# Fused embedding, attention and ternary feed-forward on one core: the engine orders written anew, two query positions in one 32-bit word, value sums of both row halves copied at once

## The chip, the cores and the metric

The kernel runs on 1 core of one Trainium2 chip. The metric is the device time of one launch in microseconds (us), measured on the core; a profiled execution also gives its span, from the first to the last instruction.

## The reference

128 images become 16 patch tokens each, 32 text tokens are appended, and the 48 tokens of 256 features go through one attention block and one quantised linear block. LayerNorm carries no gain in the outer calls.

```python
h = einsum('bnf,of->bno', patches(x), W) + b + pos_emb     # (128, 16, 256), 768 features per patch
h = concatenate([h, txt], axis=1)                          # (128, 48, 256)
# attention: 16 heads of width 16, causal mask; the (48, 768) projection is viewed as (16 heads, 48, 48) and split
x = layernorm(h) @ W_qkv + b_qkv
x = x.reshape(B, 16, 48, 48); q, k, v = split(x, 3, axis=-1)
attn = softmax(einsum('bhse,bhte->bhst', q, k) * 512 ** -0.5 + causal_mask)
h = h + (attn @ v).reshape(B, 48, 256) @ W_out + b_out
# feed-forward: second normalisation, clip to a range set by the largest |xn| of the whole input, ternary weights
xn = layernorm(layernorm(h), eps=1e-3) * gamma + beta
y = clip(xn * 128 / max(abs(xn)), -128, 128) @ clip(round(w / mean(abs(w))), -1, 1)
h = h + y * (max(abs(xn)) * mean(abs(w)) / 128)
```

## The kernel before

The 128 images are taken in 16 groups (`ST`) of 8 images. A group has 384 tokens, 3 row tiles (`R`) of 128 partitions by 256 features, kept in `H`. There is no scheduler: every engine has a queue written by hand, and semaphores order them. `iterations` calls each engine's `*_iteration(s)` for s from -1 to 16; in iteration s three groups are in flight:

- group s + 2 (`emb`): patch embedding, `pe_embed` in two halves (L352), `dve_embed`, `stats1`;
- group s + 1 (`nxt`): first normalisation (`z1`, L605), its turn on TensorE (`pe_norm`), the split of it into two 16-bit parts (`hT`), six projections `pe_project` (L377) with their bias adds (L699) into `qkv`, the split of queries and keys into a high 16-bit part (ScalarE, L482 and L483) and a low one (GpSimd, L561 and L563), and the 32x32 turns of them on VectorE (`dve_turn`, L709), and the turn of the values on TensorE (L390) with its copies into `vT` (L502);
- group s (`cur`): the attention, in 8 units of 16 heads-and-images each. Unit t is: scores (`pe_scores`, L283, 32 small matmuls), scale and mask and row maximum (VectorE, L590 and L594), subtraction of the maximum (GpSimd, L538), exponential (ScalarE, L459), turn of the probabilities (`pe_turn`, L296), copy (ScalarE `PT`, L453), value sums (`pe_values`, L312). After each four units ScalarE copies the two banks of value sums into `OT` (`act_half`, L514, two operations);
- group s - 1 (`prev`): units 6 and 7 as far as they are left, the 32x32 turn `O` of all value sums (L618), the division by the row sum (L620, L627), the turn of the outputs (L406), the output projection for each of three row tiles (`pe_project_out`, L417) with its residual add (`dve_residual`, L692), `stats2`, second normalisation `z2` (L662), its turn (`pe_turn_norm`, L429) and the copy with gain into `XNT` (L527).

In `pe_iteration` the tables `EMBED`, `NORM`, `PROJECT`, `VALUES`, `OUTPUTS`, `PROJECT_OUT` and `NORM2` say at which of the 8 slots, and after which part of it, a stage of another group stands. Both score buffers, the probability buffers and `PT` are double; `psP` (turned probabilities) and `psC` (outputs and second normalisation) are one PSUM bank each. A query word of `qp` (32 bits) carries one 16-bit value and 16 empty bits; a key word of `kp` carries the high and the low part. After the last iteration all engines find the global maximum and run the second linear layer (L968).

## Time and profile before

| | |
|---|---|
| median of 3 runs | 679.46 us (677.69 to 679.52) |
| the profiled execution's own time | 681.56 us |
| its span | 679.7 us |
| TensorE matmul busy | 585.8 us (86%) |
| VectorE busy | 526.4 us (77%) |
| ScalarE busy | 318.0 us (47%) |
| GpSimd busy | 276.9 us (41%) |
| mean granted TensorE clock | 0.93 |

A busy share is of the whole span. The matmul row counts time in which a matmul is in flight, so it says how little TensorE stood still, not how well it was used. The granted clock is a share of full speed: 1.00 is 2.4 GHz, 0.50 is 1.2 GHz.

### The profile page before, as it was taken

The numbers are of one execution on the slowest core, as the hardware profiler recorded it, in microseconds if no ns is written. First come the engines' busy times: TensorE is split into PE (matmuls) and PEld (weight loads), VectorE is DVE, ScalarE is ACT, GpSimd is POOL, SyncE is SP. The second block draws the span as 40 slices with busy tenths as digits, with TensorE's granted clock in tenths as the row PEclk, the third lists the DMA queues.
The fourth block names the chain that finished last, engine by engine and source line by source line (L and its number), as shares of the span: only waits on it lengthen the run. The fifth ranks groups of instructions, "written<-read, shape, count | busy, mean of one in ns | idle before, by whom it ended". The sixth has DMA issues, their size and how long they took to land.

```text
span 679.7 us, 23853 instructions
## 1 busy us (share of the span) xinstructions
PE 585.8 (86%) x10406; PEld 436.8 (64%) x10406; DVE 526.4 (77%) x984; ACT 318.0 (47%) x653; POOL 276.9 (41%) x313
## 2 busy tenths in 40 slices
PE   4479889899998989899899898998989899786497
PEld 3246667676666666667667676766676666665376
DVE  4666778887879796988787888879787978652697
ACT  0234636464555454545546374556564545532121
POOL 0145454545445362635263545444453635320000
PEclk9679999999899999999898999899989979876699
DMA  7301010101010101010100001010000000000044
GB/s 235 89 1 49 11 40 9 43 3 49 2 49 2 49 3 48 3 49 3 48 2 20 32 7 45 2 49 2 25 4 10 2 3 3 3 2 1 0 185 186
DMA packets 11848, 23.29 MB, mean 34 GB/s; under 512 B 2144, under 2 KB 5856, under 8 KB 11744
## 3 DMA queue, kind: packets, MB, share of 16 engines
q1 hardware_dynamic: 11744, 21.77, 9.7%
q8 instruction: 82, 1.34, 0.9%
q14 instruction: 22, 0.18, 0.1%
HBM read 13.37 MB, written 6.29 MB: 29 GB/s over the span
## 4 chain that ended last, share of the span: by engine, by line
PE 41%; DVE 35%; issue 11%; POOL 7%; ACT 3%; DMA 1%; SPq 1%; DVEq 0%; POOLq 0%; ACTq 0%
PE psA L377 6%; PE psA L352 6%; PE psO L312 6%; DVE Sm L590 5%; PE psS L283 5%; DVE qT L709 4%; PE psPC L296 4%; DVE O L618 4%; DVE z L662 4%; DVE kT L709 4%; DVE qkv L699 3%; POOL kp L563 3%; DVE mx L594 3%; PE psPC L417 3%; DVE st L714 3%
## 5 line engine op out<-in xcount | busy, mean ns | idle before, releaser
L538 POOL TENSOR_TENSOR Pr<-Sm,mx 128x384 f32<-128x384 f32 x128 | 109.7, 857 | 259.5 <-DVE mx L594 258.7
L453 ACT ACTIVATE PT<-psPC 128x384 f32<-128x384 f32 x128 | 64.4, 503 | 187.4 <-PE psPC L296 187.0
L590 DVE SCALAR_TENSOR_TENSOR Sm<-psS,small,mask 128x384 f32<-128x384 f32 x128 | 76.3, 596 | 83.2 <-PE psS L283 83.2
L377 PE MATMUL psA<-wq,hT 128*128 128x384 f16 x576 | 112.8, 335 | 19.2 <-DVE qkv L699 16.2
L312 PE MATMUL psO<-PT,vT 48*17 48x48 f32 x4096 | 114.4, 208 | 2.6 <-ACT PT L453 2.5
L312 PEld LDWEIGHTS psO<-PT,vT 48*17 48x17 f32 x4096 | 94.9, 96 | 33.1 <-issue 26.7
L283 PEld LDWEIGHTS psS<-kT,qT 32*48 32x48 f16 x4096 | 65.6, 97 | 42.5 <-issue 39.3
L296 PE MATMUL psPC<-ident,Pr 128*128 128x128 f32 x512 | 87.3, 296 | 0.0
L377 PEld LDWEIGHTS psA<-wq,hT 128*128 128x128 f16 x576 | 50.2, 100 | 54.9 <-DVE qkv L699 18.3
L283 PE MATMUL psS<-kT,qT 32*48 32x48 f16 x4096 | 82.1, 181 | 2.1 <-DVE kT L709 2.1
L594 DVE TENSOR_REDUCE mx<-Sm 128x8 f32<-128x384 f32 x128 | 70.8, 553 | 4.4
L514 ACT ACTIVATE OT<-psO 128x384 f32<-128x384 f32 x64 | 48.5, 865 | 53.5 <-PE psO L312 53.4
L459 ACT ACTIVATE Pr<-Pr 128x384 f32<-128x384 f32 x128 | 66.8, 522 | 11.2 <-POOL Pr L538 10.3
L352 PE MATMUL psA<-tw_sb,xp 128*128 128x256 f32 x192 | 58.7, 453 | 9.0 <-DMA xp<-x_patches 8.9
L296 PEld LDWEIGHTS psPC<-ident,Pr 128*128 128x128 f32 x512 | 59.3, 147 | 11.1 <-issue 0.2
L563 POOL TENSOR_TENSOR kp<-qkv,kp 128x512 f16<-128x512 f32 x48 | 62.0, 1291 | 0.0
L417 PE MATMUL psPC<-wo_sb,z 128*128 128x256 f32 x176 | 50.0, 408 | 7.6 <-DVE H L692 7.6
L699 DVE TENSOR_TENSOR qkv<-psA,bq_sb 128x384 f32<-128x384 f32 x96 | 51.1, 546 | 5.8 <-PE psA L377 5.8
L502 ACT ACTIVATE vT<-psA 48x256 f32<-48x256 f32 x128 | 52.6, 411 | 1.8 <-PE psA L390 0.3
L709 DVE STREAM_TRANSPOSE qT<-qp 128x512 f32<-128x512 f32 x48 | 50.8, 1059 | 3.2 <-POOL kp L563 2.4
L352 PEld LDWEIGHTS psA<-tw_sb,xp 128*128 128x128 f32 x192 | 41.5, 230 | 16.9 <-issue 9.8
L709 DVE STREAM_TRANSPOSE kT<-kp 128x512 f32<-128x512 f32 x48 | 49.6, 1033 | 0.0
(102 smaller groups left out, 762.0 us busy)
## 6 DMA issues: line engine op xcount, KB each, us to landing
xp<-x_patches SPq DMA_DIRECT2D x16, 384.0 KB, 4.0
out<-H SPq DMA_DIRECT2D x16, 384.0 KB, 2.3
H<-txt_whole SPq DMA_DIRECT2D x16, 240.0 KB
H<-emb SPq DMA_DIRECT2D x32, 40.0 KB
tw_sb<-tok_w SPq DMA_DIRECT2D x1, 768.0 KB, 5.0
O<-w_qkv SPq DMA_DIRECT2D x1, 768.0 KB, 6.9
H<-emb SPq DMA_DIRECT2D x16, 48.0 KB
bq_sb<-b_qkv SPq DMA_DIRECT2D x1, 384.0 KB, 8.0
```

The lines of the kernel that those rows point to most:

```text
L283: mm = nc.tensor.matmul(psS[t % 2][64 * v:64 * v + S, slot, 0:S], qT16[par][32 * c:32 * c + 32, g * S:(g + 1) * S, 1], kT16[par][32 * c:32 ...
L296: mm = nc.tensor.transpose(psP[:, k, :], Pr[un % 2][:, 2 * k:2 * k + 2, :].rearrange("p a b -> p (a b)"), ident[:])
L312: mm = nc.tensor.matmul(psO[hu][32 * c:32 * c + D + 1, (2 * kk + v) * S:(2 * kk + v + 1) * S], vT[up][64 * hu:64 * hu + S, g, :], PT[un % ...
L352: mm = nc.tensor.matmul(A_bank(1 - par, 0)[:, 0:E], xp[par][:, k, :], tw_sb[:, k, :], start=(k == 0), stop=(k == KX - 1))
L377: mm = nc.tensor.matmul(A_bank(par, 3 + 2 * r + ch)[:, 0:384], hT16[:, hw, k, r * P:(r + 1) * P], wq16[:, ww, k, ch * 384:(ch + 1) * 384], ...
L417: mm = nc.tensor.matmul(C_bank(s, 2 + r)[:, 0:E], saT[:, k, r * P:(r + 1) * P], wo_sb[:, k, :], start=(k == 0), stop=(k == KT - 1))
L538: nc.gpsimd.tensor_tensor(Pr[t % 2][:, :, 0:S], Sm[t % 2][:], mx[t % 2][:].unsqueeze(2).to_broadcast([P, SLOTS, S]), ALU.subtract).then_in ...
L563: nc.gpsimd.tensor_tensor(kp16[:, :, :, 0].rearrange("p j (u d) -> p j u d", u=2), rows[:, :, D:2 * D].unsqueeze(2).to_broadcast([P, J, 2, ...
L590: nc.vector.scalar_tensor_tensor(Sm[t % 2][:], psS[t % 2][:, :, 0:S], unscale, mask[:].unsqueeze(1).to_broadcast([P, SLOTS, S]), ALU.mult, ...
L594: nc.vector.tensor_reduce(mx[t % 2][:], Sm[t % 2][:], AX.X, ALU.max).then_inc(s_max, 1)
L699: nc.vector.tensor_tensor(qkv[:, r, ch * 384:(ch + 1) * 384], A_bank(par, 3 + 2 * r + ch)[:, 0:384], bq_sb[:, ch * 384:(ch + 1) * 384], AL ...
L709: nc.vector.transpose(view, src[:]).then_inc(qk_t, 1)
```

## The change

Four things are edited.

1. **Orders.** `pe_iteration`, `act_iteration`, `pool_iteration` and `dve_iteration` become plain lists of calls, with a `*_head` in place of iteration -1. The turns of the second normalisation move from iteration s - 1's own group to the next iteration (`pe_turn_norm(pe, s - 2, ...)`), with an `*_end` for the last group.
2. **Queries.** Two query positions, 2i and 2i + 1, share a 32-bit word of `qp`; `qp` and `qT` are half as long and the turn of the queries has 256 words per partition instead of 512. The keys are unchanged.
3. **Value sums.** The score slots are numbered so that one row half owns eight neighbouring heads, and `act_half` copies both PSUM banks in one operation of 768 columns instead of two of 384.
4. **Output projection.** Row tiles 0 and 1 are projected into one bank and added in one operation of 512 columns; row tile 2 follows alone. It was three of 256.

```diff
-        qp = [sb(f"qp{i}", [P, J, 32]) for i in range(2)]
+        qp = [sb(f"qp{i}", [P, J // 2, 32]) for i in range(2)]
-        qT = [sb(f"qT{i}", [P, 32 * S]) for i in range(2)]
+        qT = [sb(f"qT{i}", [P, 32 * S // 2]) for i in range(2)]
...
         def pe_iteration(pe, s, par, prev, cur, nxt, emb):
-            for t in range(8):
...
+            if emb:
+                pe_embed(pe, s + 2, par, 0)
+            if s >= 2:
+                pe_turn_norm(pe, s - 2, 0)
+            if prev:
+                pe_values(pe, s - 1, 1 - par, 6)
+            if cur:
+                pe_scores(pe, s, par, 0, None, prev)
+                pe_scores(pe, s, par, 1, 0, prev)
+            if emb:
+                pe_embed(pe, s + 2, par, 1)
+            if prev:
+                pe_turn(pe, s - 1, 1 - par, 7)
...
-                    g = 16 * hh + 2 * slot + v
+                    g = 16 * hh + 8 * (slot % 2) + 2 * (slot // 2) + v
...
-                                              qT16[par][32 * c:32 * c + 32, g * S:(g + 1) * S, 1],
+                                              qT16[par][32 * c:32 * c + 32, g * S:(g + 1) * S],
...
-            nc.scalar.activation(qp16[:, :, 0:D, 1], rows[:, :, 0:D], ACT.Copy).then_inc(qk_hi, 1)
+            nc.scalar.activation(qp16[:, :, 0:D, :], rows[:, :, 0:D].rearrange("p (i h) c -> p i c h", h=2),
+                                 ACT.Copy).then_inc(qk_hi, 1)
...
-            for hu in range(2):
-                dst = OT[:, :, 16 * hh:16 * hh + 16].rearrange("p s (k u v) -> p u k v s", u=2, v=2)[:, hu]
-                src = psO[hu][:, 0:8 * S].rearrange("p (k v s) -> p k v s", k=4, v=2)
-                a = nc.scalar.activation(dst, src, ACT.Copy)
-            a.then_inc(o_ev, 1)
+            dst = OT[:, :, 16 * hh:16 * hh + 16].rearrange("p s (u w) -> p u w s", u=2)
+            turned_o = pairs[1][:, :, 0:8 * S].rearrange("p u (w s) -> p u w s", s=S)
+            nc.scalar.activation(dst, turned_o, ACT.Copy).then_inc(o_ev, 1)
...
-        def dve_residual(dve, s, r):
-            dve.wait_ge(w_mm, after(s, 3, r + 1))
-            if r == 0:
+        def dve_residual(dve, s, part):
+            dve.wait_ge(w_mm, after(s, 2, part + 1))
+            if part == 0:
                 dve.wait_ge(h_bias, after(s, 1, 1))
-            h = H[:, s:s + 1, r * E:(r + 1) * E]
-            nc.vector.tensor_tensor(h, h, C_bank(s, 2 + r)[:, 0:E].unsqueeze(1), ALU.add).then_inc(w_ev, 1)
+            cols = slice(0, 2 * E) if part == 0 else slice(2 * E, 3 * E)
+            h = H[:, s:s + 1, cols]
+            n = cols.stop - cols.start
+            nc.vector.tensor_tensor(h, h, C_bank(s, 2 + part)[:, 0:n].unsqueeze(1), ALU.add).then_inc(w_ev, 1)
...
-            for dst, src in ((qT[par], qp[r % 2]), (kT[par], kp[r % 2])):
-                view = dst[:].rearrange("p (g s) -> p s g", s=S)[:, r * J:(r + 1) * J, :]
+            for dst, src, n in ((qT[par], qp[r % 2], J // 2), (kT[par], kp[r % 2], J)):
+                view = dst[:].rearrange("p (g s) -> p s g", g=32)[:, r * n:(r + 1) * n, :]
                 nc.vector.transpose(view, src[:]).then_inc(qk_t, 1)
```

**First place: TensorE where one iteration passes into the next.** The names are those of the tiles written and read: `psS` scores, `psPC<-ident,Pr` turned probabilities, `psO` value sums, `psA<-ident,qkv` turned values, `psPC<-ident,z2` the second normalisation, `psA<-tw_sb,xp` the embedding, `psA<-ident,z1` the first normalisation. Before, iteration 1 into iteration 2:

```order
L390 MATMUL psA<-ident,qkv 48x128 x8
L283 MATMUL psS<-kT1,qT1 48x48 x32
L429 MATMUL psPC<-ident,z2 128x128 x3
L312 MATMUL psO<-PT1,vT1 17x48 x16
L296 MATMUL psPC<-ident,Pr0 128x128 x4
L429 MATMUL psPC<-ident,z2 128x128 x3
L352 MATMUL psA<-tw_sb,xp0 128x256 x3
L283 MATMUL psS<-kT0,qT0 48x48 x32
L352 MATMUL psA<-tw_sb,xp0 128x256 x3
```

After the change the same place reads:

```order
L449 MATMUL psA<-ident,qkv 48x128 x8
L397 MATMUL psO<-PT1,vT1 17x48 x16
L381 MATMUL psPC<-ident,Pr0 128x128 x4
L411 MATMUL psA<-tw_sb,xp0 128x256 x3
L490 MATMUL psPC<-ident,z2 128x128 x3
L397 MATMUL psO<-PT1,vT1 17x48 x16
L368 MATMUL psS<-kT0,qT0 48x48 x48
L411 MATMUL psA<-tw_sb,xp0 128x256 x3
L381 MATMUL psPC<-ident,Pr1 128x128 x4
```

The first turn of `z2`, which stood right behind the last scores, now stands behind the turned values, value sums, one turn and half an embedding; the second turn of it has moved out of the piece, to behind the first two projections of the next iteration. The scores of unit 7 (the row of 32 before) are further up, split in two.

**Second place: VectorE in the second half of an iteration.** `H<-H,psPC` are the residual adds, `qT` and `kT` the 32x32 turns, `qkv` the bias adds of the projections, `st1`/`mv1` and `st2`/`mv2` the statistics of the two normalisations. Before:

```order
L692 TENSOR_TENSOR H<-H,psPC 128x256
L709 STREAM_TRANSPOSE qT1<-qp0 128x16x32
L709 STREAM_TRANSPOSE kT1<-kp0 128x16x32
L699 TENSOR_TENSOR qkv<-psA,bq_sb 128x384
L692 TENSOR_TENSOR H<-H,psPC 128x256
L714 BN_STATS st1<-H 128x6 x3
L717 BN_AGGR mv1<-st1 128x2 x3
L590 SCALAR_TENSOR_TENSOR Sm1<-psS,small,mask 128x384
L594 TENSOR_REDUCE mx1<-Sm1 128x8
L692 TENSOR_TENSOR H<-H,psPC 128x256
L699 TENSOR_TENSOR qkv<-psA,bq_sb 128x384
```

After:

```order
L877 TENSOR_TENSOR H<-H,psPC 128x512
L894 STREAM_TRANSPOSE qT1<-qp0 128x8x32
L894 STREAM_TRANSPOSE kT1<-kp0 128x16x32
L884 TENSOR_TENSOR qkv<-psA,bq_sb 128x384 x2
L899 BN_STATS st1<-H 128x6 x3
L902 BN_AGGR mv1<-st1 128x2 x3
L797 SCALAR_TENSOR_TENSOR Sm1<-psS,small,mask 128x384
L801 TENSOR_REDUCE mx1<-Sm1 128x8
L877 TENSOR_TENSOR H<-H,psPC 128x256
L884 TENSOR_TENSOR qkv<-psA,bq_sb 128x384
```

Two residual adds are one, the turn of the queries has 8 blocks of 32 words instead of 16, and two bias adds (of the fourth and fifth projection) stand together ahead of the statistics, both behind the first residual add; before, the fourth stood further up.

**Third place: VectorE at the end of the iteration.** `z2` is the second normalisation of group s - 1, `z1` the first one of group s + 1. Before:

```order
L590 SCALAR_TENSOR_TENSOR Sm0<-psS,small,mask 128x384
L594 TENSOR_REDUCE mx0<-Sm0 128x8
L662 TENSOR_SCALAR z2<-H,mv2,small 128x256 x3
L590 SCALAR_TENSOR_TENSOR Sm1<-psS,small,mask 128x384
L594 TENSOR_REDUCE mx1<-Sm1 128x8
L709 STREAM_TRANSPOSE qT1<-qp0 128x16x32
L709 STREAM_TRANSPOSE kT1<-kp0 128x16x32
L590 SCALAR_TENSOR_TENSOR Sm0<-psS,small,mask 128x384
L594 TENSOR_REDUCE mx0<-Sm0 128x8
L605 TENSOR_SCALAR z1<-H,mv1,small 128x256 x3
```

After:

```order
L797 SCALAR_TENSOR_TENSOR Sm1<-psS,small,mask 128x384
L801 TENSOR_REDUCE mx1<-Sm1 128x8
L847 TENSOR_SCALAR z2<-H,mv2,small 128x256 x3
L894 STREAM_TRANSPOSE qT1<-qp0 128x8x32
L894 STREAM_TRANSPOSE kT1<-kp0 128x16x32
L809 TENSOR_SCALAR z1<-H,mv1,small 128x256 x3
L797 SCALAR_TENSOR_TENSOR Sm0<-psS,small,mask 128x384
L801 TENSOR_REDUCE mx0<-Sm0 128x8
```

`z2` moves behind the mask and maximum of unit 7, and `z1` ahead of those of unit 0 of the next iteration.

## Rows read from the trace of the kernel before

**Rows 1.** Busy time by stretch: start:end, length, then each engine's, clock, DMA, GB/s.

```profile
45.05:75.42 30.37, 26.94 (x549) 19.90 (x549) 21.69 (x44) 14.54 (x32) 14.09 (x16) 0.94 0.10 29
84.97:120.24 35.27, 32.22 (x640) 23.93 (x638) 29.00 (x55) 19.00 (x41) 17.30 (x19) 1.00 0.08 25
299.65:336.43 36.78, 33.73 (x640) 25.33 (x638) 29.82 (x56) 19.13 (x41) 17.30 (x19) 0.95 0.07 23
75.42:544.67 469.25, 428.64 (x8296) 319.04 (x8294) 388.68 (x729) 247.48 (x521) 226.16 (x249) 0.98 0.07 22
544.67:616.73 72.06, 62.62 (x1262) 48.35 (x1262) 45.61 (x82) 33.59 (x69) 24.55 (x27) 0.82 0.01 3
```

**Rows 2.** Waits, whole span: waiter <- awaited: us in total, times, longest.

```profile
PE psPC L429 <- DVE z L662: 17.4, 14, 1.3
PE psA L377 <- DVE qkv L699: 16.2, 14, 1.2
...
PE psPC L417 <- DVE H L692: 7.6, 14, 0.6
```

**Rows 3.** Timeline, TensorE, one iteration: start, length, then what [idle before <- releaser].

```profile
305.62 1.15 PE L377 MATMUL psA<-wq,hT 128*128 128x384 f16 x6
...
318.93 1.07 PE L390 MATMUL psA<-ident,qkv 128*48 128x128 f32 x8
...
324.18 0.55 PE L429 MATMUL psPC<-ident,z 128*128 128x128 f32 x3 [1.23 <-DVE z L662]
...
327.37 1.96 PE L352 MATMUL psA<-tw_sb,xp 128*128 128x256 f32 x6
...
329.79 1.56 PE L352 MATMUL psA<-tw_sb,xp 128*128 128x256 f32 x6
331.28 0.86 PE L312 MATMUL psO<-PT,vT 48*17 48x48 f32 x32
332.07 0.66 PE L296 MATMUL psPC<-ident,Pr 128*128 128x128 f32 x4
332.65 0.60 PE L283 MATMUL psS<-kT,qT 32*48 32x48 f16 x32
333.18 0.88 PE L363 MATMUL psA<-ident,z 128*128 128x128 f32 x6
```

**Rows 4.** Costliest groups of the page: busy us, mean ns | idle before, releaser.

```profile
L538 POOL TENSOR_TENSOR Pr<-Sm,mx 128x384 f32<-128x384 f32 x128 | 109.7, 857 | 259.5 <-DVE mx L594 258.7
...
L590 DVE SCALAR_TENSOR_TENSOR Sm<-psS,small,mask 128x384 f32<-128x384 f32 x128 | 76.3, 596 | 83.2 <-PE psS L283 83.2
...
L594 DVE TENSOR_REDUCE mx<-Sm 128x8 f32<-128x384 f32 x128 | 70.8, 553 | 4.4
...
L459 ACT ACTIVATE Pr<-Pr 128x384 f32<-128x384 f32 x128 | 66.8, 522 | 11.2 <-POOL Pr L538 10.3
...
L563 POOL TENSOR_TENSOR kp<-qkv,kp 128x512 f16<-128x512 f32 x48 | 62.0, 1291 | 0.0
```

**Rows 5.** Timeline, VectorE, one iteration, and the last group's normalisation.

```profile
299.65 1.78 DVE L618 STREAM_TRANSPOSE O<-OT 128x1536 f32<-128x1536 f32 x1 [1.00 <-ACT OT L514]
...
311.83 1.07 DVE L709 STREAM_TRANSPOSE qT<-qp 128x512 f32<-128x512 f32 x1
...
322.15 1.97 DVE L662 TENSOR_SCALAR z<-H,mv,small 128x256 f32<-128x256 f32 x3
...
329.90 0.62 DVE L590 SCALAR_TENSOR_TENSOR Sm<-psS,small,mask 128x384 f32<-128x384 f32 x1 [2.66 <-PE psS L283]
...
632.24 1.06 DVE L662 TENSOR_SCALAR z<-H,mv,small 128x256 f32<-128x256 f32 x3 [1.25 <-POOL small L579]
```

**Rows 6.** Timeline, ScalarE, one iteration.

```profile
320.05 1.68 ACT L502 ACTIVATE vT<-psA 48x256 f32<-48x256 f32 x4
...
322.75 0.48 ACT L453 ACTIVATE PT<-psPC 128x384 f32<-128x384 f32 x1
...
334.89 1.50 ACT L514 ACTIVATE OT<-psO 128x384 f32<-128x384 f32 x2 [0.19 <-PE psO L312]
```

More of the change, by code:

```diff
@@ new lines, in pe_iteration @@
+            if prev:
+                pe_project_out(pe, s - 1, 0)
+            if nxt:
+                pe_project(pe, s + 1, 1 - par, 2, 0)
+            if cur:
+                pe_turn(pe, s, par, 3)
+            if prev:
+                pe_project_out(pe, s - 1, 1)
+            if cur:
+                pe_scores(pe, s, par, 5, 0, prev)
+                pe_scores(pe, s, par, 5, 1, prev)
+                pe_values(pe, s, par, 2)
+                pe_values(pe, s, par, 3)
+            if s == 0:
+                pe_columns(pe, "mean")
@@ L414, in pe_project_out @@
             elif not last(s):
-                pe.wait_ge(w_ev, after(s, 3, r))
-            for k in range(KT):
-                mm = nc.tensor.matmul(C_bank(s, 2 + r)[:, 0:E], saT[:, k, r * P:(r + 1) * P], wo_sb[:, k, :],
-                                      start=(k == 0), stop=(k == KT - 1))
+                pe.wait_ge(w_ev, after(s, 2, 1))
+            for r in (0, 1) if part == 0 else (2,):
+                for k in range(KT):
+                    mm = nc.tensor.matmul(C_bank(s, 2 + part)[:, (r % 2) * E:(r % 2 + 1) * E],
+                                          saT[:, k, r * P:(r + 1) * P], wo_sb[:, k, :],
+                                          start=(k == 0), stop=(k == KT - 1))
             mm.then_inc(w_mm, 1)
@@ new lines, in dve_iteration @@
+            if prev:
+                dve_residual(dve, s - 1, 0)
+            if s == 0:
+                dve_across(dve, "mean", ALU.add)
+            if nxt:
+                dve_turn(dve, s + 1, 1 - par, 0)
+                dve_project(dve, s + 1, 1 - par, 1, 1)
+                dve_project(dve, s + 1, 1 - par, 2, 0)
+            if emb:
+                stats1(dve, s + 2, par)
+            if cur:
+                dve_scores(dve, s, 5, prev)
+            if prev:
+                dve_residual(dve, s - 1, 1)
@@ new lines, in dve_iteration @@
+            if nxt:
+                dve_project(dve, s + 1, 1 - par, 2, 1)
+            if prev:
+                stats2(dve, s - 1)
+            if s == 0:
+                dve.wait_ge(col_mm, 2)
+                nc.vector.tensor_scalar(small[:, 2:3], whole[:, 0:1], 1.0 / (E * E), None, ALU.mult).then_inc(s_prep, 1)
+            if cur:
+                dve_scores(dve, s, 6, prev)
+            if nxt:
+                dve_turn(dve, s + 1, 1 - par, 1)
+            if cur:
+                dve_scores(dve, s, 7, prev)
@@ new lines, in stats2, with dve_norm2 @@
+        def stats2(dve, s):
+            dve.wait_ge(w_ev, after(s, 2, 2))
+            stats(dve, s, st2, mv2, bn2, av2)
+        def dve_norm2(dve, s):
+            dve.wait_ge(r2, after(s, 1, 1))
+            if not (s == 0):
+                dve.wait_ge(t_mm, after(s - 1, 2, 2))
+            for r in range(R):
+                nc.vector.tensor_scalar(z2[:, r, :].unsqueeze(1), H[:, s:s + 1, r * E:(r + 1) * E],
+                                        mv2[:, r, 0:1], rs2[:, r:r + 1], ALU.subtract, ALU.mult).then_inc(zz2, 1)
@@ L746, in sp_iteration, with iterations @@
             place_e(sp, s + 2, par)
-        def iterations(eng, iteration, after_first=None):
-            iteration(eng, -1, 1, False, False, True, True)
+        def iterations(eng, head, iteration, after_first=None, end=None):
+            head(eng)
             if after_first:
@@ L803, in _ @@
                 act.wait_ge(w_ffn_in, 16 * 3)
-                iterations(act, act_iteration)
+                iterations(act, act_head, act_iteration, end=act_end)
                 act.wait_ge(g_sc, 3)
@@ L942, in _ @@
                 pe.wait_ge(s_one, ONES)
-                iterations(pe, pe_iteration)
+                iterations(pe, pe_head, pe_iteration, end=pe_end)
                 pe.wait_ge(g_max, 1)
```

506 lines of the change are left out of this document (297 added, 209 removed).

## The prediction

> **What bounds the kernel now.** I read the busy time by stretch first [rows 1]. Cut from one first embedding half to the next, the kernel has a head, a first iteration of 30.37 us, thirteen iterations of 469.25 us together (36.10 each), and a last stretch of two iterations without an embedding, 72.06 us. The reader is to see two things. In the iteration at full clock TensorE has a matmul in flight for 32.22 of 35.27 us, and VectorE works 29.00: two engines run close together, TensorE first. And the other iteration, of 36.78 us, holds the same work (640 matmul records in both) at a mean clock of 0.95: 1.51 us more, for nothing but clock.
>
> The view of waits says where TensorE's missing 3.05 us go [rows 2]: 1.2 us for `z2` (the second normalisation), 1.2 us for a bias add of `qkv`, 0.5 us for a residual add, each once per iteration, 14 times (17.4, 16.2 and 7.6 us). All three are waits for VectorE, which itself stands still for TensorE elsewhere: 2.66 us ahead of the first mask of an iteration [rows 5], 83.2 us in all ahead of `Sm` [rows 4]. Two engines that wait for each other in turn, neither full: an order problem. The timeline shows the clock's part [rows 3]: TensorE waits 1.23 us for `z2` at 324.18, and behind it an embedding half takes 1.96 us at 327.37 where the next takes 1.56. The granted clock of that iteration is below full [rows 1].
>
> **Terms of the change.**
>
> *Work on TensorE.* No matmul goes. Three units' scores stand in two halves instead of two units', which I put at 0.13 us. So the floor of an iteration is 32.22 + 0.13 = 32.35 us. Reading the query operand from packed rather than every-second 16-bit values may help the 32 score matmuls (0.60 us with overlap, rows that take 0.53 to the next start [rows 3]); no row shows it: from no gain to, at the most, a quarter of 8 x 0.53 us, which is 1.06 us an iteration. I take none, as the nearest rows, values at 0.79 for the same count with four-byte operands, show no cheap path.
>
> *Work on VectorE.* The query turn takes 1.07 us for 512 words [rows 5], the contiguous turn of 1536 words 1.78. If only the difference of the two rows counted (0.71 us for 1024 words), 256 words fewer save 0.18 us; if the time is all words, 0.53. I take 0.45, nearer the proportional end, because the 512 words written with a stride cost nearly twice what the contiguous ones do per word. 3 x 0.45 plus about 0.15 for joined residual adds: 29.00 becomes 27.5 us per iteration. None of that is a gain by itself; it is room.
> The Trainium skill, "Vector Engine (DVE) Microarchitecture Reference", section 3.8, has the turn sustain one element per cycle per lane. The contiguous row agrees (1536 in 1.78 us), the strided one does not reach it. By it the saving would be an estimated 0.27 us a turn, and the room of an iteration 0.5 us smaller.
>
> *Work on ScalarE.* Two copies of `OT` take 1.50 us together [rows 6]; one of 768 columns saves at most one fixed part, 0 to 0.2 us twice an iteration. I take 0: the pair already overlaps.
>
> *Orders.* I walked the new lists from row to row, TensorE's start of the first embedding half being 0. TensorE's own slots are the distances to the next start: embedding half 1.49, value sums 0.79, turn 0.58, scores 0.53, first normalisation 0.81, a projection 1.08, four turned values 1.0 [rows 3]. The chain of a unit from its scores to its turn is mask 0.60, maximum 0.55, subtraction 0.86, exponential 0.52 and some 0.25 of handing over [rows 4]: 2.8 us. Where the three old waits were:
> - `z2`: its six turns were due right behind the last scores. Now VectorE finishes `z2` (1.97 us [rows 5]) at about 33.3, and its turn is due at 34.2 (1.49 into the next iteration). Slack 0.9.
> - `qkv`: VectorE adds the first projection at 11.1 to 11.6, behind the output turn that ends at 11.05; the third projection, which needs its bank, is due at 12.3. Slack 0.7. Before, the mask of another unit stood between them.
> - Residual: the first add waits for the joined projection, which ends at 20.2, and is done at 20.9; the last row tile's projection is due at 21.8. Slack 0.9.
>
> What is late next. (a) VectorE divides the outputs at 12.3 to 13.6; their turn is due at 14.0: slack 0.4. (b) VectorE stands 1.6 us in front of the first residual add, and everything of group s + 1 queues behind it: query and key turn, two bias adds, statistics, then mask 5, second statistics, mask 6, turn, mask 7, `z2` and the last turn, which ends at 34.65. The first scores of the next iteration need it at 35.17: slack 0.5. (c) On ScalarE the copies of the turned values start at 27.96, last 1.7, the query and key parts take 1.0 to the next `PT` [rows 6], so `PT` of unit 5 is ready at 31.2 to 31.3 and the value sums want it at 31.08: a wait of 0.2. (d) GpSimd has the last low key part (1.29 [rows 4]) done at 32.8, ahead of the turn at 33.3.
> So one iteration is 32.35 + 0.35 of small waits = 32.7 us. With no stand above 0.3 us the half-clock piece has nothing ahead of it of the kind the row at 324.18 shows, and I take the full clock.
>
> **The sum**, on the profiled execution (span 679.7):
> - thirteen iterations: 13 x 32.7 = 425.1 against 469.25: -44.1
> - head and first iteration: the query turn ends half a microsecond earlier on the way to the first scores (-0.45); TensorE stood 3.4 of 30.37 us and I give back 2.5 of it: -3.0
> - the last stretch, 72.06 us with 9.4 of standing and a clock of 0.82. Iteration 14: 32.35 less 2 x 1.49 of embedding = 29.4, plus 0.95, since without an embedding the first scores come before the last key turn. Iteration 15 to its last value sums: 32.35 less 2.98, 0.81, 6 x 1.08 and 2.0 = 20.1, plus what is left of units 6 and 7 and of the second normalisation's turn, 3.0, plus 5 of waits (the output turn, the chain of 2.8 us per unit with nothing else to do) = 28.1. Together 58.4. The stands of about 1 us come back here, and so may half clock; I add 4.1 for it: 62.5, -9.6
> - from there to the end nothing on the path changes.
>
> -56.7: span 623.0, own time 624.9 (1.86 above the span, as before). The median of the runs shown is 2.1 below the profiled execution's own time, so **623 us**, -8.3%.
>
> **Rivals.**
> - *VectorE becomes the bound* (20%). For it: slack of 0.4 to 0.5 at (a) and (b); VectorE is at 27.5 of 32.7 us and its durations hang on GpSimd: `z2` takes 1.97 us beside it and 1.06 alone [rows 5]. Against it: I used the long ones. If the stretch from 20.2 to the next scores grows by 2.0 us, the excess over the slack is 1.5 a round: 13 x 1.5 + 2 = 21 more, 644 us.
> - *The change does not do what it says for the turns* (5%): a packed turn costs what it did. Three times 0.45 more in stretch (b), 0.85 past its slack, 13 times: 634 us.
> - *Scores also gain* (5%): a quarter of the score matmuls' time, 1.06 x 15, gone from the floor: 607 us.
> - *Slower* (5%): the stand at the first residual add. The path from 20.2 to the next first scores would have to be 4 us longer than my 14.4 for an iteration to reach 36.1, and then it decides alone. The mechanism is GpSimd against VectorE: in that stretch GpSimd has 8.7 us of work (three subtractions, two low parts of 2.0, two reciprocal roots). If VectorE stopped for six of those, the iteration is 38 us: 13 x 1.9 more than now and the tail's clock as it is, 700 us. Against it, the z2 row again: three operations that lie wholly beside GpSimd are stretched by 0.9 us in 1.97, not stopped.
> The Trainium skill, "SBUF — State Buffer", on its two sides and the shared port pair, makes that pair an exclusive lock held for a whole instruction, the loser blocking fully; that speaks for this rival. The row does not bear it out for `z2`.
>
> **Chances and range.** The forecast has 65%: slacks are thin but on many places at once, and its own range is 612 to 635. The two rivals above it fill the range up, scores below it: 80% lies in 609 to 648. About 0.3% is what a measurement of this kernel can tell from no change. Faster by over 0.3%: 0.93; within: 0.02; slower: 0.05.
>
> **What would show each step.** Right: iterations of 32.5 to 33 us with the granted clock at 1.00; `z2`, `qkv` and residual gone from TensorE's waits; a query turn of 0.55 to 0.65 us beside a key turn of 1.03 as before; one `OT` copy of 1.5 us; VectorE's largest idle ahead of the first residual add, 1.5 us. Wrong: TensorE waiting once an iteration for the last `kT` (rival one), or for `z1` of the outputs (slack (a)); a half-clock piece in the thirteen iterations, 1.5 us each as the pair of rows in [rows 1] shows; or a stretch of GpSimd's query part grown by its new pattern (every second position read), which sits ahead of each turn.

## The result and the profile after

The changed kernel takes **608.99 us** in the median of 4 runs (607.61 to 610.18), the kernel before 679.49 (4 runs, 677.69 to 681.47): ratio **0.896**, 95% interval 0.893 to 0.900. The forecast was 623 with a range of 609 to 648: the direction was right, the size 14 us short, and the median lies just below the range. The profiled execution of the change took 607.92 us, its span is 606.1.

The busy time by stretch stands beside [rows 1], with the columns as there: an iteration from the middle, cut from one output turn to the next, then the last three such distances, the first two of them together.

```profile
235.57:266.81 31.24, 30.11 (x640) 24.01 (x638) 27.99 (x56) 20.12 (x39) 16.13 (x19) 1.00 0.09 28
...
454.48:518.70 64.22, 59.22 (x1242) 46.91 (x1241) 52.79 (x97) 39.42 (x74) 32.18 (x37) 0.88 0.01 3
518.70:545.36 26.66, 23.91 (x473) 19.75 (x471) 14.67 (x27) 11.86 (x22) 6.10 (x8) 0.71 0.01 2
```

Three things are to be seen. The iteration is 31.24 us instead of 35.27 or 36.78, and the same from one to the next: the alternation is gone, and with it the clock of 0.95. TensorE's matmuls, 640 records as before, are in flight for 30.11 us where they were for 32.22. And the last three distances are at a clock of 0.88 and 0.71: there the half clock is still in the kernel, as it was before (0.86, 1.00 and 0.74 in the same three).

The waits, whole span, answer to [rows 2]:

```profile
DVE hT L815 <- ACT hT L577: 22.3, 16, 1.9
...
DVE H L877 <- PE psPC L477: 15.8, 15, 1.1
...
PEld psPC L490 <- DVE z L847: 12.2, 14, 2.1
...
PE psPC L490 <- DVE z L847: 7.0, 14, 1.8
```

TensorE's waits for a residual add (7.6 us before) are gone and that for a bias add of `qkv` ahead of a projection with them; the one for `z2` fell from 17.4 to 7.0 us, of which 1.8 is one wait near the end. In their place VectorE waits 1.1 us for the joined output projection in every iteration. The timeline of TensorE in one iteration, beside [rows 3]:

```profile
288.36 1.53 PE L411 MATMUL psA<-tw_sb,xp 128*128 128x256 f32 x6
290.19 0.55 PE L490 MATMUL psPC<-ident,z 128*128 128x128 f32 x3 [0.30 <-DVE z L847]
290.67 0.86 PE L397 MATMUL psO<-PT,vT 48*17 48x48 f32 x32
291.79 0.71 PE L368 MATMUL psS<-kT,qT 32*48 32x48 f16 x48 [0.26 <-DVE kT L894]
292.43 1.56 PE L411 MATMUL psA<-tw_sb,xp 128*128 128x256 f32 x6
...
300.75 1.15 PE L436 MATMUL psA<-wq,hT 128*128 128x384 f16 x6
301.73 0.60 PE L381 MATMUL psPC<-ident,Pr 128*128 128x128 f32 x4
...
305.82 1.89 PE L477 MATMUL psPC<-wo_sb,z 128*128 128x256 f32 x8
307.55 1.14 PE L436 MATMUL psA<-wq,hT 128*128 128x384 f16 x6
...
310.43 1.39 PE L397 MATMUL psO<-PT,vT 48*17 48x48 f32 x64
311.75 1.15 PE L436 MATMUL psA<-wq,hT 128*128 128x384 f16 x6
...
314.16 1.07 PE L449 MATMUL psA<-ident,qkv 128*48 128x128 f32 x8 [0.18 <-DVE qkv L884]
...
318.17 0.86 PE L397 MATMUL psO<-PT,vT 48*17 48x48 f32 x32 [0.40 <-ACT PT L584]
```

Four waits are left, 0.30, 0.26, 0.18 and 0.40 us: 1.14 together, against 31.24 less 30.11, which is 1.13. VectorE in the same iteration, beside [rows 5]:

```profile
307.75 0.69 DVE L877 TENSOR_TENSOR H<-H,psPC 128x512 f32<-128x512 f32 x1 [1.11 <-PE psPC L477]
308.35 0.81 DVE L894 STREAM_TRANSPOSE qT<-qp 128x256 f32<-128x256 f32 x1
308.95 1.10 DVE L894 STREAM_TRANSPOSE kT<-kp 128x512 f32<-128x512 f32 x1
309.92 0.98 DVE L884 TENSOR_TENSOR qkv<-psA,bq_sb 128x384 f32<-128x384 f32 x2
...
319.06 2.31 DVE L847 TENSOR_SCALAR z<-H,mv,small 128x256 f32<-128x256 f32 x3
321.30 0.80 DVE L894 STREAM_TRANSPOSE qT<-qp 128x256 f32<-128x256 f32 x1
321.89 1.07 DVE L894 STREAM_TRANSPOSE kT<-kp 128x512 f32<-128x512 f32 x1
```

From the first residual add at 307.75 to the end of the last key turn at 322.96 VectorE does not stand once, and 0.06 us behind that end TensorE starts the first scores of the next iteration (323.02). From those scores TensorE needs 15.9 us to the end of the joined output projection (291.79 to 307.7, with next to no standing). The two stretches follow each other: 15.9 + 15.2 = 31.1 us. That ring (each of two engines waits once per iteration for the other's stretch), not the 30.11 us in which TensorE has a matmul in flight, sets the iteration.

Why `z2` takes 2.31 us is seen on GpSimd beside it: first its timeline, then `z2`'s three instructions of the same iteration (least, median and greatest duration in ns).

```profile
318.12 0.71 POOL L690 TENSOR_TENSOR qp<-qkv,qp 128x256 f16<-128x256 f32 x1
318.79 1.28 POOL L692 TENSOR_TENSOR kp<-qkv,kp 128x512 f16<-128x512 f32 x1
320.02 0.89 POOL L670 TENSOR_TENSOR Pr<-Sm,mx 128x384 f32<-128x384 f32 x1
```

```profile
L847 DVE TENSOR_SCALAR z<-H,mv,small x3: 400/915/1155, 319.1 to 321.0; 128x256 f32<-128x256 f32 x3
```

The first starts at 319.06 and ends after 1.155 us, at 320.21, 0.14 behind the end of GpSimd's `kp`; the second, 0.915 us from 320.14, ends at 321.05, 0.14 behind the end of `Pr`; the third takes 0.40, its length alone. They are held until GpSimd's instruction is over, one after the other.

### The profile page after: what moved, and what is told of

Same layout as the page of the kernel before. It is cut to its first block, busy times and chain, and to the rows that moved or that the text cites. A ratio compares the mean times of both kernels' runs of the same rounds, so it can differ in the third digit from the quotient of the medians.

```text
span 606.1 us, 23805 instructions
## 1 busy us (share of the span) xinstructions
PE 542.9 (90%) x10406; PEld 428.4 (71%) x10406; DVE 498.6 (82%) x968; ACT 332.9 (55%) x621; POOL 259.8 (43%) x313
## 3 DMA queue, kind: packets, MB, share of 16 engines
q8 instruction: 82, 1.34, 0.9%
## 4 chain that ended last, share of the span: by engine, by line
PE 47%; DVE 32%; issue 12%; POOL 3%; ACT 3%; DMA 1%; SPq 1%; POOLq 0%; ACTq 0%; DVEq 0%
PE psA L436 10%; PE psO L397 6%; PE psS L368 6%; DVE kT L894 6%; PE psPC L381 6%; DVE qT L894 4%; PE psA L411 4%; DVE st L899 4%; PE psPC L477 4%; DVE z L847 4%; DVE Sm L797 4%; DVE qkv L884 3%; PE psS L1155 2%; PE psA L422 2%; DVE mx L801 2%
## 5 line engine op out<-in xcount | busy, mean ns | idle before, releaser
L397 PE MATMUL psO<-PT,vT 48*17 48x48 f32 x4096 | 107.5, 207 | 6.6 <-ACT PT L584 6.4
L397 PEld LDWEIGHTS psO<-PT,vT 48*17 48x17 f32 x4096 | 90.8, 96 | 21.1 <-ACT PT L584 11.8
L436 PEld LDWEIGHTS psA<-wq,hT 128*128 128x128 f16 x576 | 55.0, 100 | 35.1 <-issue 3.4
L368 PEld LDWEIGHTS psS<-kT,qT 32*48 32x48 f16 x4096 | 59.2, 97 | 25.8 <-issue 17.4
L368 PE MATMUL psS<-kT,qT 32*48 32x48 f16 x4096 | 72.7, 181 | 3.7 <-DVE kT L894 3.7
L411 PE MATMUL psA<-tw_sb,xp 128*128 128x256 f32 x192 | 52.8, 416 | 8.6 <-DMA xp<-x_patches 8.6
L612 ACT ACTIVATE OT<-psO 128x768 f32<-128x768 f32 x32 | 48.4, 1511 | 7.4 <-PE psO L397 7.4
L704 POOL TENSOR_SCALAR small<-mv 128x3 f32<-128x3 f32 x32 | 6.4, 199 | 103.3 <-DVE mv L902 102.1
L411 PEld LDWEIGHTS psA<-tw_sb,xp 128*128 128x128 f32 x192 | 36.4, 202 | 16.7 <-issue 11.9
L477 PE MATMUL psPC<-wo_sb,z 128*128 128x256 f32 x176 | 43.1, 381 | 0.0
```

What stands on the lines that cost most here:

```text
L368: mm = nc.tensor.matmul(psS[t % 2][64 * v:64 * v + S, slot, 0:S], qT16[par][32 * c:32 * c + 32, g * S:(g + 1) * S], kT16[par][32 * c:32 * ...
L397: mm = nc.tensor.matmul(psO[hu][32 * c:32 * c + D + 1, (2 * kk + v) * S:(2 * kk + v + 1) * S], vT[up][64 * hu:64 * hu + S, g, :], PT[un % ...
L411: mm = nc.tensor.matmul(A_bank(1 - par, 0)[:, 0:E], xp[par][:, k, :], tw_sb[:, k, :], start=(k == 0), stop=(k == KX - 1))
L436: mm = nc.tensor.matmul(A_bank(par, 3 + 2 * r + ch)[:, 0:384], hT16[:, hw, k, r * P:(r + 1) * P], wq16[:, ww, k, ch * 384:(ch + 1) * 384], ...
L477: mm = nc.tensor.matmul(C_bank(s, 2 + part)[:, (r % 2) * E:(r % 2 + 1) * E], saT[:, k, r * P:(r + 1) * P], wo_sb[:, k, :], start=(k == 0), ...
```

## The experiments

Each edit is to the changed kernel unless it says otherwise. Ratios are to the kernel before, run on the same chip; an iteration is the distance of two output turns in the middle of the loop.

**Is it the ring?** One spare VectorE operation of 0.34 us per iteration, once behind the first residual add, once ahead of it.

```diff
+        def dve_spare(dve):
+            nc.vector.tensor_scalar(spare_t[:], bq_sb[:, 0:384], 1.0, None, ALU.mult)
...
+            if prev:
+                dve_spare(dve)
             if emb:
                 stats1(dve, s + 2, par)
```

In the second kernel the call stands directly ahead of `dve_residual(dve, s - 1, 0)`.

> The changed kernel with one more VectorE operation per iteration, a scaling of 384 columns into a spare tile that nobody reads (0.3 to 0.5 us), placed behind the first residual add, ahead of the first statistics. Ring theory: the iteration grows by the whole length of the operation. Floor theory: by nothing, since VectorE still idles 2.8 us an iteration.

> The same extra operation, placed ahead of the first residual add, where VectorE idles 1.1 us. Ring theory: the iteration stays at 31.24 (within 0.05). Floor theory: the same as with the operation behind, no growth in both. A theory of plain VectorE load: both grow alike.

Behind: 611.63 us (0.899, 0.895 to 0.903), iteration 31.50 (+0.26). Ahead: 608.57 us (0.894, 0.889 to 0.899), iteration 31.24, unchanged. The whole times of the two are not to be told apart; the iterations are, as each one in the middle of the loop takes 31.48 to 31.52 us in the first kernel and 31.23 to 31.25 in the second. From the start of the spare operation to the next start it is 0.26 us (its 0.34 us overlap with the next), so behind the add all of it is paid. Ahead of the add nothing is, and VectorE's stand there shrinks from 1.11 to 0.84 us. That is the ring of the two stretches; an engine that was simply full would have paid in both.

```profile
237.38:268.88 31.50, 30.12 (x640) 24.01 (x638) 28.25 (x57) 20.09 (x39) 16.12 (x19) 1.00 0.09 28
```

```profile
236.93:268.17 31.24, 30.12 (x640) 24.00 (x638) 28.26 (x57) 20.10 (x39) 16.16 (x19) 1.00 0.09 28
```

VectorE's busy time is the same in the two (28.25 and 28.26).

**Where did TensorE's 2.1 us go?** A distance is from an operation's start to the next one's. In the rows of before and after it is shorter for most operations on 128x128 tiles when another such operation follows, and for scores and value sums when more of their own kind follow. A projection's distance is 0.98 us ahead of another 128x128 matmul (301.73 less 300.75 above) and 1.08 ahead of 32- or 48-row tiles, as in these rows of the kernel before:

```profile
298.71 1.15 PE L377 MATMUL psA<-wq,hT 128*128 128x384 f16 x6
299.79 0.60 PE L283 MATMUL psS<-kT,qT 32*48 32x48 f16 x32
300.31 1.15 PE L377 MATMUL psA<-wq,hT 128*128 128x384 f16 x6
301.39 0.86 PE L312 MATMUL psO<-PT,vT 48*17 48x48 f32 x32
```

The output projection does not fit the pattern: ahead of scores it takes 0.96 us in one place and 1.07 in another. Scores take 0.31, 0.51, 0.64 and 0.84 us for 16, 32, 48 and 64 matmuls, value sums 0.79 for 32 and 1.32 for 64 (311.75 less 310.43). The old order had 18 runs of small tiles in an iteration, the new one 9. Summed by kind, distances less marked waits, before to after: scores 4.57 to 3.96, projections 6.39 to 5.86, output projection 3.0 to 2.69, value sums 6.39 to 6.13, turns 4.3 to 4.07, the rest 0.27 less. These sums hold small stands as well that the profile does not mark, so the 2.1 us are not all a matter of what follows what. The first experiment cuts such runs again: between scores of unit 5 and values of unit 2, between values of 2 and 3, between the scores of 6 and 7. As the values of unit 3 then meet the scores of unit 6, 9 runs become 11.

```diff
-            if prev:
-                pe_project_out(pe, s - 1, 1)
             if cur:
                 pe_scores(pe, s, par, 5, 0, prev)
                 pe_scores(pe, s, par, 5, 1, prev)
+            if prev:
+                pe_project_out(pe, s - 1, 1)
+            if cur:
                 pe_values(pe, s, par, 2)
+            if nxt:
+                pe_project(pe, s + 1, 1 - par, 2, 1)
+            if cur:
                 pe_values(pe, s, par, 3)
...
-                pe_turn(pe, s, par, 4)
                 pe_scores(pe, s, par, 6, 0, prev)
                 pe_scores(pe, s, par, 6, 1, prev)
+                pe_turn(pe, s, par, 4)
                 pe_scores(pe, s, par, 7, 0, prev)
```

> The changed kernel with TensorE's list altered at three places so that three runs of small-tile matmuls (scores and value sums) are cut in two: last projection of the outputs between the scores and value sums of units 5 and 2, a projection between the value sums of units 2 and 3, one turn between the scores of units 6 and 7. No instruction is added. Switch theory (each passage from 128x128 matmuls into a run of small tiles and back costs about 0.25 us of TensorE): TensorE's own work grows by 0.5 to 0.9 us per iteration; these places lie outside TensorE's half of the ring, so the iteration grows by that much less the slack there, 0 to 0.5 us. Rival (no switch cost, the old list's extra time was something else): matmul distances unchanged, iteration at 31.2 or moved only by other waits.

```profile
236.51:268.10 31.59, 30.78 (x640) 24.22 (x638) 28.34 (x56) 19.59 (x39) 16.15 (x19) 1.00 0.09 28
```

The same 640 matmuls are in flight for 30.78 us, 0.67 more; this iteration grew by 0.35 and others by 0.2 (31.43), since the ring takes some of it up. Over the whole kernel it is 611.27 us (0.8997, 0.896 to 0.903), not to be told from the change. The size fits the rows: values parted 0.26, scores parted 0.18, two more passages between tile sizes at 0.1 each.

The second does it from the other side: the kernel before, with the value sums moved directly behind the scores in its loop, so that 18 runs become 10.

```diff
-                pe_stages(pe, s, par, prev, nxt, emb, t, 1)
                 if u := unit(s, par, t - 2, prev, cur):
                     pe_values(pe, *u)
+                pe_stages(pe, s, par, prev, nxt, emb, t, 1)
```

> The kernel before with one change of its order: in each slot the value sums stand directly behind the scores, and the stage that stood between them follows. Nothing else is changed, and no instruction goes. It joins 7 to 8 runs of small-tile matmuls per iteration. Switch theory (0.2 to 0.25 us each): TensorE has 1.5 to 2 us less work an iteration, busy time at full clock from 32.2 to 30.4 us; what of it the waits eat is open, 650 to 670 us. Rival (no switch cost): busy time stays 32.2 and the time changes only by waits, 675 to 685.

```profile
267.40:303.78 36.38, 32.20 (x640) 24.15 (x639) 30.00 (x56) 19.20 (x41) 17.32 (x19) 1.00 0.08 24
```

680.45 us, 1.004 (1.001 to 1.007). The 30.4 us that I expected of TensorE did not come: 32.20. Scores followed by values still take 0.52 and 0.79, so joining unlike kinds saves only the 0.1 us of the operation in front; and several distances held 0.1 to 0.3 us more than their kind takes elsewhere (turns of 0.60, 0.72 and 0.75 for 0.44 to 0.49), behind new waits for `hT` (14.7 us in all) and `PT`. So "fewer runs" is not the whole rule: what pays is like beside like, and the experiment does not separate the passage from those small stands. The iteration at full clock is longer here than before, 36.38 for 35.27 us, by those waits. The run shows one more thing: TensorE stands 0.94, 0.94 and 0.71 us in an iteration of this kernel (for `hT`, `qkv` and the residual) and keeps the clock at 1.00; the stand of 1.2 us for `z2` is gone from it.

**The packed words.** Once the changed kernel with the old 16 blocks of query words, once the kernel before with the new 8 (the same lines in reverse).

```diff
-        qp = [sb(f"qp{i}", [P, J // 2, 32]) for i in range(2)]
+        qp = [sb(f"qp{i}", [P, J, 32]) for i in range(2)]
...
-                                              qT16[par][32 * c:32 * c + 32, g * S:(g + 1) * S],
+                                              qT16[par][32 * c:32 * c + 32, g * S:(g + 1) * S, 1],
...
-                view = dst[:].rearrange("p (g s) -> p s g", g=32)[:, r * n:(r + 1) * n, :]
+                view = dst[:].rearrange("p (g s) -> p s g", s=S)[:, r * J:(r + 1) * J, :]
```

> The changed kernel with one edit taken back: a query word holds one position again, so the query turn has 512 words. Its turn took 0.60 us from start to next start in the changed kernel and 0.92 in the old one. Ring theory (an iteration is TensorE's stretch from the first scores to the end of the joined projection plus VectorE's stretch from the first residual add to the last key turn, both without slack): three turns lie in VectorE's stretch, less 3 x 0.05 for the key turns, so an iteration grows from 31.24 by 0.8 to 1.0 us, 12 us in all, about 620. Floor theory (TensorE's own work bounds, VectorE has room): 31.24 stays within 0.3 us, 610. If the packed query operand made the score matmuls cheaper, their 48 in a row take more than 0.64 us here.

> The kernel before with the packed query words alone, its old engine orders. Theory that the orders made the gain: VectorE's turns get 0.3 us shorter each, TensorE's three waits for VectorE (z2 1.2, bias add 1.2, residual 0.5 us) shrink in part, 0.3 to 1.2 us an iteration, 665 to 675 us. Theory that room on VectorE made it: most of the 3 us of waits go, 640 us or less.

Without the packing: 617.45 us (0.908, 0.902 to 0.913), iteration 31.84: +0.60, below the 0.8 to 1.0 expected. The three query turns do cost 0.94 us more from start to next start, but the key turns behind them cost 0.2 less, and `z2`, which now starts 0.2 us later against the same GpSimd instruction, takes 2.13 us for 2.31. The packing alone: 659.08 us (0.971, 0.969 to 0.974).

```profile
256.36:291.01 34.65, 32.13 (x640) 23.84 (x638) 29.01 (x56) 18.96 (x41) 17.22 (x19) 1.00 0.08 25
```

Up to the end of the loop every iteration is 34.67 us at the full clock: 0.6 less than the shorter one of before, and the longer one does not occur. TensorE's wait for `z2` is 0.95 us instead of 1.2 there (13.5 us in 14), and behind it no half clock follows. The wait for a bias add of `qkv` is still 1.21 us in each of these iterations. Against the mean of before, 36.10 [rows 1], that is 1.43 us an iteration: 0.60 of it by the shorter work, 0.83 by the clock.

**The joined copy of value sums** cut in two again, still behind one wait:

```diff
-            nc.scalar.activation(dst, turned_o, ACT.Copy).then_inc(o_ev, 1)
+            for hu in range(2):
+                a = nc.scalar.activation(dst[:, hu], turned_o[:, hu], ACT.Copy)
+            a.then_inc(o_ev, 1)
```

> The changed kernel with the copy of the value sums in two operations of 384 columns instead of one of 768. The single one takes 1.51 us, two took 1.50 together. Theory that the joined copy is worth nothing: iteration 31.24 within 0.05 us, 609 us. Rival: its fixed part saves 0.1 to 0.2 us on the way to the output turn, which is on VectorE's list ahead of the division.

608.12 us (0.896, 0.892 to 0.900), iteration 31.24: the copy itself is worth nothing.

**Shortening VectorE's stretch.** First the statistics of the next embedding moved from behind the first residual add to ahead of it, into the stand; then the last turn moved ahead of `z2`, with TensorE's turn of `z2` one embedding half later; then both.

```diff
+            if emb:
+                stats1(dve, s + 2, par)
             if prev:
                 dve_residual(dve, s - 1, 0)
...
-            if prev:
-                dve_norm2(dve, s - 1)
             if nxt:
                 dve_turn(dve, s + 1, 1 - par, 2)
+            if prev:
+                dve_norm2(dve, s - 1)
```

> The changed kernel with the statistics of the first normalisation (six operations, 1.3 us) moved ahead of the first residual add, into VectorE's idle time of 1.1 us. Ring theory: VectorE's stretch behind the residual add is 1.3 us shorter, starts 0.2 later; the iteration falls by 0.8 to 1.1 us to 30.1 to 30.4, where TensorE's own work stops it: 595 to 599 us. Floor theory: no change. It fails if the patch embeddings have not landed in time for the statistics.

> The changed kernel with the last query and key turn ahead of the second normalisation on VectorE, and the first turn of z2 on TensorE behind the second embedding half. z2 takes 2.3 us beside GpSimd. Ring theory: the last key turn is then held by GpSimd's low key part (done 1.0 us after the last maximum) and ends 1.2 us earlier than now; the iteration falls by up to 1.1 us, to about 30.3, and the half-clock pieces of the last two iterations, which follow waits of 1.8 and 1.6 us for z2, may go: 590 to 600 us. Floor theory: the z2 wait of 0.3 us goes, nothing else. Rival: z2 is now late for its turn, and the wait comes back there.

> The changed kernel with both moves on VectorE: first statistics ahead of the first residual add, and last turn ahead of the second normalisation (its first turn on TensorE behind the second embedding half). Alone they gave iterations of 30.73 and 30.40 us. Ring theory: with the second move VectorE waits about 1 us for GpSimd ahead of the last turn and TensorE no longer waits for the key turn, so the ring is already open; the first move adds little, 30.2 to 30.4 us, 592 us. Theory that VectorE's length still counts: a further 1 us, 29.4.

Statistics early: 600.22 us (0.884, 0.881 to 0.887), iteration 30.73. `z2` late: 593.12 us (0.875, 0.872 to 0.878), iteration 30.40. Both: 588.82 us (0.867, 0.862 to 0.872), iteration 29.95. The first gained 0.5 us where I expected 0.8 to 1.1: the 1.3 us of statistics fill the stand, but VectorE then waits 0.50 us for a projection at its next place. The second is the larger, and VectorE's timeline shows why:

```profile
252.89 0.55 DVE L801 TENSOR_REDUCE mx<-Sm 128x8 f32<-128x384 f32 x1
254.41 0.82 DVE L894 STREAM_TRANSPOSE qT<-qp 128x256 f32<-128x256 f32 x1 [0.97 <-POOL kp L692]
255.02 1.08 DVE L894 STREAM_TRANSPOSE kT<-kp 128x512 f32<-128x512 f32 x1
255.97 0.97 DVE L847 TENSOR_SCALAR z<-H,mv,small 128x256 f32<-128x256 f32 x3
```

`z2` now meets no GpSimd instruction and takes 0.97 us instead of 2.31. The turn waits 0.97 us for GpSimd's low key part instead, a time in which `z2` was held before. The move on VectorE and the one on TensorE were not tried apart. The half clock at the end of the loop, which I thought might go, stayed: 0.91, 0.89 and 0.70 in the last three distances; the stands for `z2` are gone there, and ones for `PT` of 1.27 and 1.07 us have come.

With both moves the two gains nearly add up (1.29 us for 0.51 and 0.84), where I had expected the first to add little once the ring was open. TensorE's list is the same with and without the early statistics, yet its matmuls are in flight for 0.27 us less with them, both times:

```profile
234.93:265.66 30.73, 29.84 (x640) 24.00 (x638) 28.09 (x56) 19.90 (x39) 16.22 (x19) 1.00 0.09 28
...
232.34:262.74 30.40, 29.83 (x640) 24.03 (x638) 26.73 (x56) 20.02 (x39) 16.09 (x19) 1.00 0.09 28
...
229.17:259.12 29.95, 29.56 (x640) 24.01 (x638) 26.73 (x56) 19.79 (x39) 16.18 (x19) 1.00 0.09 29
```

The rows are statistics early, `z2` late, both. So at least 0.27 us of the 30.11 were stands that the profile does not mark. What shortens them is not tried.

**Like beside like, further.** On top of the late `z2`: scores of units 1, 3 and 7 undivided, the value sums of 4 and 5 together; and the same with the early statistics.

```diff
-                pe_scores(pe, s, par, 1, 0, prev)
+                pe_scores(pe, s, par, 1, None, prev)
...
-                pe_scores(pe, s, par, 7, 1, prev)
-                pe_values(pe, s, par, 4)
             if nxt:
                 pe_turn_values(pe, s + 1, 1 - par, 1)
             if cur:
+                pe_values(pe, s, par, 4)
                 pe_values(pe, s, par, 5)
```

> The kernel with the late second normalisation (iteration 30.40 us, TensorE's own distances 29.8), and on TensorE's list the scores of units 1, 3 and 7 undivided and value sums 4 and 5 together. No instruction is added or taken. Join theory, from distances between starts: 16 scores joined to a run cost 0.13 to 0.2 us instead of 0.31, value sums behind value sums 0.53 instead of 0.79, and a 128x128 operation followed by another of its kind 0.1 us less: TensorE's own work falls by 0.9 to 1.2 us, the iteration to 29.3 to 29.7 and the time to 577 to 585 us, if VectorE (26.7 us busy) and GpSimd's low parts can follow. Rival: distances as before and the iteration at 30.4, or new waits for masks, as scores now come later.

> The joined list with the first statistics also ahead of the first residual add. If with the shorter TensorE work the ring through VectorE binds again, the iteration falls below the joined one's by 0.3 to 1.0 us; if TensorE's own work binds, both are equal within 0.1 us, or this one is worse by the later bias adds.

The first: 593.81 us (0.875, 0.872 to 0.878), iteration 30.28 against 30.40, where I had expected 29.3 to 29.7. The 64 scores do take 0.84 us, and all scores together 0.36 us less, but the time in flight did not fall (29.82 for 29.83): the value sums of 4 and 5 take 1.72 us together where 64 of them take 1.32 elsewhere, so the wait for `PT` has moved inside them, and the turned values stand 0.22 us for `vT`.

```profile
230.47:260.76 30.29, 29.82 (x640) 23.72 (x638) 26.73 (x55) 19.81 (x39) 16.08 (x19) 1.00 0.09 29
```

The second is **586.01 us** (0.864, 0.861 to 0.867), the fastest of all, 13.6% below the kernel before, and 3.6% below the changed kernel by the two ratios (0.864 by 0.896). Its iteration is 30.01, no better than the 29.95 of the kernel without the joins, and the two intervals overlap; what it has ahead is in the last iterations, 29.23 and 21.89 us for 31.34 and 24.47.

## Why the prediction was right in its direction and short in its size

The profiled span of 606.1 against the 623.0 of the sum, part by part: head and first iteration 71.1 for 72.4; thirteen iterations 404.7 for 425.1; last stretch 68.0 for 62.5; the rest 62.3 for 63.0.

- **The step that failed: "No matmul goes. Three units' scores stand in two halves ... which I put at 0.13 us. So the floor of an iteration is 32.22 + 0.13 = 32.35 us."** No matmul went, but matmuls are in flight for 30.11 us, and the same list needs no more than 29.84, as with the statistics early. I gave each operation the distance that it had in the old order, and that distance depends on what follows it. The rows that say so were in the trace of before (projections of 0.98 and 1.08 us, scores of 0.31 for 16 beside 0.52 for 32), and I took one value for each kind. The term was 2.24 us an iteration too large, 29 us over thirteen: more than the whole error of 17, since the waits and the last stretch below take part of it back. The run with three cuts gave 0.67 of it back with the same matmuls. The whole 2.24 is not shown to come from the passages: the two kernels made to join more runs were not faster for it, and small unmarked stands are in the figures of both kernels.
- **The waits: 0.35 us an iteration, measured 1.13.** I gave slack (b), VectorE from the first residual add to the last key turn, 0.5 us. My end for it, 34.65 after the embedding half, was right to 0.05 us (322.96 less 288.36 is 34.60), but for the wrong reasons: it starts 0.8 us earlier than I had, at 19.4 for 20.2, as TensorE is quicker, and lasts 15.2 instead of 14.45. Three query turns cost 0.13 more than I took each, and `z2` 0.34 more; that is 0.73 of the 0.76. So the mechanism of my first rival, given 20%, is what binds, with the sign that I had named for it, a wait for the last `kT` in every iteration (0.26 us), in a kernel faster than either case allowed for. The spare operation ahead and behind shows it.
- **VectorE's work: 27.5 us an iteration, measured 27.99.** The 29.00 that I started from is an iteration without the search for the largest value (`pmax`, 0.94 us); the others at full clock have 29.85.
- **A rival that came near by luck.** The one by which scores also gain stood at 607 us, 2 us from the measured time, but what it says did not happen: scores are no cheaper for the packing beyond the 0.1 us an iteration below.
- **Query turn: 0.45 us saved, measured 0.32** (start to next start 0.60 for 0.92). The estimate that I worked out from the Trainium skill, "Vector Engine (DVE) Microarchitecture Reference", section 3.8, 0.27 us for 256 elements, was nearer than mine.
- **Half clock in the iterations: gone, as said.** That is 1.5 us in about every second one [rows 1]. I had it from there being no stand above 0.3 us; but the old order keeps the full clock with stands of 0.95 us for `z2` and 1.21 for `qkv` (packing alone) and with two of 0.94 (joined runs), and had half clock, not every time, behind 1.23 for `z2`. The length of a stand alone does not decide it, and what exactly does stays open.
- **The last stretch: 62.5, measured 68.0.** I had 4.1 us for half clock. The rows of its first stand and what follows:

```profile
477.76 0.55 PE L490 MATMUL psPC<-ident,z 128*128 128x128 f32 x3 [1.82 <-DVE z L847]
...
486.19 3.94 PE L436 MATMUL psA<-wq,hT 128*128 128x384 f16 x12
...
511.68 0.55 PE L490 MATMUL psPC<-ident,z 128*128 128x128 f32 x3 [1.56 <-DVE z L847]
```

Two projections take 3.94 us, where they take 2.11 in an iteration of the middle. Behind the first stand the granted clock is 0.52 for 10.6 us (479.4 to 490.0), behind the second 0.50 for 17.1 us (513.9 to 531.0); that level is 1.2 GHz. From the first scores behind the first stand to the second turn of `z2` it is 10.61 us (479.36 to 489.97), the same rows in the middle of the loop take 7.43 with an embedding half of 1.40 in them: 4.6 us for this stand alone, more than I had put for both. That TensorE comes to `z2` too early here because the embedding half in front of it is missing is read from the order, not tried.
- **The ring's third member: GpSimd.** I wrote of the Trainium skill's lock ("SBUF — State Buffer") that the row of `z2` does not bear it out, as three instructions were "stretched, not stopped". That reading was wrong. In the changed kernel the first two instructions of `z2` end 0.14 us behind the end of the GpSimd instruction that they met. With the statistics early `z2` starts 0.1 us earlier against the same GpSimd instruction, and its first instruction is longer by that 0.1 (1.26 us), with the same 0.15 us between the ends (164.26 on GpSimd, 164.41 on VectorE). In the kernel before, the three instructions that I took for one stretched row take 0.405, 0.920 and 0.811 us. The first starts at 322.15, ahead of GpSimd's, and is not held; the other two end 0.15 us behind these two, at 323.39 and 324.12:

```profile
322.31 0.93 POOL L538 TENSOR_TENSOR Pr<-Sm,mx 128x384 f32<-128x384 f32 x1 [1.70 <-DVE mx L594]
323.20 0.77 POOL L561 TENSOR_TENSOR qp<-qkv,qp 128x256 f16<-128x256 f32 x1
```

GpSimd's first one, which started behind `z2`'s, is the longer by 0.1 us (0.93 for 0.83). By the Trainium skill, "SBUF — State Buffer", section "Who interferes with whom", the instruction that issues first gets the shared port pair for the whole of its length and the other blocks fully, `tensor_scalar` on operands in SBUF being among those that can. The trace agrees, at 1.34 us an iteration for `z2` (2.31 less 0.97). What I priced as a rival, an iteration of 38 us, was too broad all the same: the key turn at 317.05, wholly beside GpSimd, takes 1.10 us, where the one at 255.02 in the kernel with the late `z2`, mostly alone, takes 1.08; masks and bias adds, which read PSUM, show no such hold. The hold is read from rows of three kernels and from the 0.97 us of the late `z2`; no kernel was made for it alone.
- **As put:** the slacks of `qkv` and residual held, and so did (a): the turn of the outputs has no wait. No gain from the joined copy (1.51 us, and the run with two copies). Next to none from the scores' operand: 48 of them take 0.64 us packed and 0.66 unpacked, all of an iteration 3.97 and 4.05. The wait for `PT` came, 0.40 for 0.2. VectorE stands 1.11 us ahead of the residual add, put at 1.5 and as its largest; the largest is 1.4 ahead of `hT` (22.3 in 16), which costs nothing that the rows show.

## What to carry to other kernels

Distances read from an old order are prices of pairs, not of operations: before a new order of matmuls is walked, read each kind's distance by what follows it. Like tiles beside like are worth some 0.1 to 0.26 us a join here, and only where no wait takes it back: the kernel with three cuts lost 0.67 us in flight, and those with joins won nothing there. When an order's waits are small and spread, look for the ring, the chain of stretches on two engines that closes on itself, and test it with a spare operation on either side of the stand. An instruction that takes twice its length beside another engine should be read instruction by instruction: its end may hang on the other's end. Here moving it by one place, with its turn on TensorE moved too, won 0.84 us an iteration, more than the packed words' 0.60 in the same order.

## What the runs showed of the hardware

- VectorE's two-scalar normalisation of 128x256 values takes 0.32 to 0.41 us alone, and 0.81 to 1.26 when it starts while a GpSimd instruction on SBUF runs, ending 0.14 to 0.15 us behind that one each time. Where it starts first, it takes 0.405 us and the GpSimd instruction is 0.1 us longer.
- 16, 32, 48 and 64 score matmuls in a row: 0.31, 0.51, 0.64, 0.84 us; 32 and 64 value sums: 0.79 and 1.32. A projection on 128x128 tiles costs 1.08 us ahead of small tiles and 0.98 ahead of its like, a turn of four mostly 0.52 to 0.59 and 0.43 to 0.49.
- A strided 32x32 turn of 256 words takes 0.80 us, 0.60 to the next start; of 512 words 1.00 to 1.11; a contiguous one of 1536 words 1.78.
